# Softmax division moved into the transposing products, with more filler products and new orders, in a fused attention and expert block

### What is the reference?

```python
# token layer: 144 tokens of 64 numbers for each image
Q, K, V = (feat @ w.T + b for w, b in ((wq, bq), (wk, bk), (wv, bv)))
scores = softmax(Q @ K.T / sqrt(64), axis=-1)
h = (scores @ V) @ wo.T + bo
h = concatenate([h, txt], axis=1)              # 272 tokens
# stream block on layernorm(h): tanh and sine phases, cumulative sums, gates, a second norm
h = h + attn(layernorm(h))
# experts on layernorm(h): two of eight, weighted
out = 0
for e in range(8):
    out = out + w_dense[:, e:e+1] * (gelu(x @ W1[e] + b1[e]) @ W2[e] + b2[e])
h = h + out
```

### What does the change do?

`probs_n` no longer multiplies the probabilities. It writes, for each of the four row blocks, a 72x72 diagonal of the reciprocals (identity times reciprocal, 72x288 in all) into a new tile `rdiag`. `probs_t` replaces each transpose by a product of the undivided piece with that diagonal, which turns and divides in one step. TensorE's list has 37 filler products at 29 places in place of 18 at 7. The lists of all engines but the DMA queue's have a new order, and all banks are new. By ScalarE's list the tables are loaded 7 times in place of 9.

```diff
+        rdiag = early(128, 2, 4, SC)
...
                     dve.wait_ge(S["exps"], i + 1)
                     dve.reciprocal(rinv[0:SC, i % 2, :], rsum[0:SC, i % 2, :]).then_inc(S["rowinv"], 1)
                     dve.wait_ge(S["rowinv"], i + 1)
-                    dve.tensor_tensor(probs[0:SC, i % 2, :, :], probs[0:SC, i % 2, :, :],
-                                      rinv[0:SC, i % 2, :].unsqueeze(2).to_broadcast([SC, 4, SI]), ALU.mult)\
+                    if i == 0:
+                        dve.wait_ge(ld["ident"], 16)
+                    if i >= 2:
+                        dve.wait_ge(S["pt_mm"], i - 1)
+                    dve.tensor_tensor(rdiag[0:SC, i % 2, :, :], ident[0:SC, 0:SC].unsqueeze(1).to_broadcast([SC, 4, SC]),
+                                      rinv[0:SC, i % 2, :].unsqueeze(2).to_broadcast([SC, 4, SC]), ALU.mult)\
                         .then_inc(S["pnorm"], 1)
...
-                                ins = pe.transpose(ps[0:SC, bank("scores", i) + h, SI * t + SC * c:SI * t + SC * c + SC],
-                                                   probs[0:SC, i % 2, 2 * h + c, SC * t:SC * t + SC],
-                                                   ident[0:SC, 0:SC])
+                                ins = pe.matmul(ps[0:SC, bank("scores", i) + h, SI * t + SC * c:SI * t + SC * c + SC],
+                                                probs[0:SC, i % 2, 2 * h + c, SC * t:SC * t + SC],
+                                                rdiag[0:SC, i % 2, 2 * h + c, :], start=True, stop=True)
...
     "pe": order("""
-qk:0 qk:1 val:0 scores:0 val:1 qk:2 val:2 scores:1 qk:3 spare:2 scores:2 probs_t:0 spare:3 scores:3 probs_t:1
-spare:3 mix:0 mix:1 val:3 probs_t:2 spare:3 qk:4 probs_t:3 qk:5 h0_t:0 scores:4 qk:6 mix:2 mix:3 spare:3
-scores:5 qk:7 spare:2 ln2_w:0 h0_t:1 probs_t:4 scores:6 probs_t:5 xn_t:0 val:4 val:5 val:6 scores:7 values:0
-mix:4 mix:5 spare:2 h0_t:2 val:7 xn_t:1 probs_t:6 values:1 probs_t:7 hidden:0 hidden:1 hidden:2 phases:0
+qk:0 qk:1 spare:1 scores:0 spare:1 val:0 val:1 qk:2 spare:1 scores:1 spare:1 qk:3 val:2 spare:1 scores:2
+probs_t:0 probs_t:1 spare:1 scores:3 spare:2 qk:4 probs_t:2 val:3 mix:0 mix:1 spare:2 val:4 val:5 h0_t:0
+probs_t:3 spare:1 scores:4 spare:1 qk:5 qk:6 val:6 mix:2 mix:3 spare:1 scores:5 spare:1 qk:7 spare:3 scores:6
+probs_t:4 h0_t:1 spare:2 xn_t:0 probs_t:5 spare:1 scores:7 spare:1 ln2_w:0 mix:4 spare:1 values:0 spare:1
+hidden:0 mix:5 probs_t:6 h0_t:2 spare:1 mix_gate:0 xn_t:1 bias_t:0 probs_t:7 values:1 spare:1 hidden:1 hidden:2
+phases:0 phases:1 spare:2 phases:2 mix:6 spare:1 val:7 content:0 h0_t:3 gate_z:0 mix:7 xn_t:2 h0_t:4 content:1
...
     "act": order("""
-hidden:6 phases:5 phases:6 hidden:7 phases:7 xn2_t:0 route_f:0 recall:2 gate_t:3 gate_h:4 expert:0 expert:1
-trig:5 trig:6 route_t:0 recall:3 expert:2 expert:3 weights_t:0 recall:4 recall:5 recall:6 expert:4 expert:5
-expert:6 expert:7 norm_s:1 norm_s:2 trig:7 expert:8 expert:9 expert:10 expert:11 expert:12 expert:13 expert:14
+trig:3 trig:4 gate_h:4 phases:6 phases:7 gate_t:2 trig:5 recall:2 recall:3 xn2_t:0 route_f:0 expert:0 expert:1
+expert:2 expert:3 expert:4 route_t:0 weights_t:0 gate_t:3 recall:4 recall:5 expert:5 gate_t:4 trig:6 trig:7
+norm_s:1 norm_s:2 expert:6 expert:7 expert:8 expert:9 recall:6 expert:10 expert:11 expert:12 expert:13 expert:14
...
```

More of the change, by code:

```diff
@@ L84 @@
 BANKS = {
[L85 to L108, removed]
[4 rows of a table removed]
-    "expert_out": [(4,), (0,), (7,), (4,), (7,), (6,), (3,), (5,), (7,), (4,), (1,), (5,), (6,), (1,), (6,), (3,),
-        (6,), (7,), (3,), (7,), (3,), (5,), (0,), (7,), (5,), (1,), (7,), (3,), (4,), (5,), (0,), (2,), (4,), (0,),
-        (6,), (2,), (6,), (5,), (0,), (3,)],
@@ L116 @@
-    "finish": [(3,), (2,), (4,), (1,), (7,)],
+    "ln2_w": [(5,)],
+    "qk": [(4, 6), (5, 7), (7, 6), (7, 2), (1, 0), (0, 1), (3, 6), (7, 3)],
+    "val": [(4,), (3,), (3,), (4,), (0,), (1,), (2,), (4,)],
+    "scores": [(0,), (4,), (6,), (2,), (4,), (0,), (6,), (3,)],
+    "mix": [(1,), (5,), (7,), (3,), (2,), (2,), (7,), (6,)],
+    "h0_t": [(7,), (2,), (2,), (7,), (6,)],
+    "xn_t": [(4, 5), (1, 5), (3, 0), (1, 5), (7, 4)],
+    "mix_gate": [(0,), (4,), (1,), (5,), (3,)],
+    "gate_z": [(1,), (4,), (4,), (4,), (6,)],
@@ new lines @@
+    "hidden": [(0,), (0,), (2,), (2,), (2,), (0,), (4,), (6,)],
+    "values": [(5,), (6,), (7,), (0,), (5,), (2,), (0,), (3,)],
+    "content": [(5,), (4,), (1,), (2,), (0,), (1,), (5,), (2,)],
+    "phases": [(4,), (0,), (2,), (0,), (4,), (0,), (5,), (2,)],
+    "memory": [(0,), (4,), (0,), (2,), (6,), (2,), (2,), (4,)],
+    "recall": [(6,), (2,), (0,), (3,), (7,), (4,), (5,), (5,)],
+    "combine": [(6, 3), (3, 7), (1, 0), (0, 2), (7, 6)],
+    "norm_s": [(2,), (6,), (3,), (2,), (1,)],
+    "attn_out": [(2,), (7,), (0,), (0,), (7,)],
@@ new lines @@
+    "xn2_t": [(0, 4), (7, 6), (7, 0), (0, 5), (4, 3)],
+    "route": [(5,), (4,), (0,), (5,), (3,)],
+    "logit_t": [(6,), (1,), (1,), (7,), (6,)],
+    "weights_t": [(2,), (4,), (1,), (7,), (7,)],
+    "bias_t": [(2,)],
+    "expert": [(0,), (4,), (0,), (4,), (2,), (4,), (1,), (4,), (6,), (0,), (0,), (4,), (2,), (6,), (0,), (4,), (6,),
[4 rows of a table added]
+    "expert_out": [(2,), (5,), (7,), (1,), (6,), (3,), (1,), (5,), (4,), (2,), (3,), (6,), (1,), (3,), (0,), (3,),
+        (1,), (6,), (5,), (2,), (7,), (0,), (2,), (0,), (7,), (4,), (1,), (1,), (4,), (2,), (2,), (1,), (3,), (0,),
+        (1,), (6,), (5,), (2,), (6,), (2,)],
@@ L117 @@
+    "finish": [(5,), (4,), (4,), (3,), (1,)],
 }
@@ L121 @@
 FOLD_BANK = 0
-CLOSING = (7, 2, 5)
+CLOSING = (1, 5, 3)
 PIX_LOADS = [16 * (1 + (a < NP // 2 < b)) for a, b in PAIR_SETS]
@@ L136 @@
     "pe": order("""
-qk:0 qk:1 val:0 scores:0 val:1 qk:2 val:2 scores:1 qk:3 spare:2 scores:2 probs_t:0 spare:3 scores:3 probs_t:1
-spare:3 mix:0 mix:1 val:3 probs_t:2 spare:3 qk:4 probs_t:3 qk:5 h0_t:0 scores:4 qk:6 mix:2 mix:3 spare:3
-scores:5 qk:7 spare:2 ln2_w:0 h0_t:1 probs_t:4 scores:6 probs_t:5 xn_t:0 val:4 val:5 val:6 scores:7 values:0
-mix:4 mix:5 spare:2 h0_t:2 val:7 xn_t:1 probs_t:6 values:1 probs_t:7 hidden:0 hidden:1 hidden:2 phases:0
-phases:1 mix:6 mix:7 phases:2 mix_gate:0 h0_t:3 h0_t:4 xn_t:2 mix_gate:1 gate_z:0 bias_t:0 content:0 content:1
@@ new lines @@
+content:2 values:2 spare:1 mix_gate:1 spare:1 hidden:3 memory:0 memory:1 hidden:4 recall:0 recall:1 gate_z:1
+spare:1 mix_gate:2 combine:0 values:3 xn_t:3 content:3 xn_t:4 phases:3 spare:1 phases:4 spare:3 hidden:5
+hidden:6 hidden:7 spare:1 norm_s:0 spare:1 mix_gate:3 phases:5 attn_out:0 mix_gate:4 content:4 gate_z:2 phases:6
+phases:7 memory:2 memory:3 values:4 recall:2 recall:3 xn2_t:0 values:5 route:0 memory:4 expert:0 memory:5
+expert:1 logit_t:0 expert:2 expert:3 expert:4 content:5 content:6 values:6 gate_z:3 gate_z:4 weights_t:0
@@ new lines @@
+recall:4 recall:5 combine:1 combine:2 expert:5 expert_out:0 expert_out:1 expert_out:2 norm_s:1 norm_s:2 expert:6
+expert:7 expert:8 expert:9 memory:6 memory:7 attn_out:1 attn_out:2 content:7 expert_out:3 expert_out:4 recall:6
+expert:10 expert:11 expert:12 expert:13 expert:14 expert:15 expert_out:5 combine:3 xn2_t:1 expert_out:6
+expert_out:7 xn2_t:2 values:7 norm_s:3 route:1 route:2 expert:16 logit_t:1 expert:17 expert:18 expert:19
+expert:20 expert:21 expert:22 expert:23 recall:7 weights_t:1 attn_out:3 logit_t:2 combine:4 expert_out:8
@@ new lines @@
+expert_out:9 expert_out:10 norm_s:4 finish:0 expert:24 expert:25 expert:26 expert:27 expert:28 expert:29
+expert:30 expert_out:11 expert_out:12 expert_out:13 expert_out:14 weights_t:2 attn_out:4 expert:31 expert:32
+expert:33 expert:34 expert:35 expert:36 expert:37 expert:38 expert:39 expert_out:15 expert_out:16 xn2_t:3
+xn2_t:4 expert_out:17 expert_out:18 expert_out:19 route:3 route:4 expert:40 expert:41 expert:42 expert:43
+logit_t:3 logit_t:4 expert:44 expert:45 expert:46 expert:47 expert:48 expert_out:20 expert_out:21 expert_out:22
@@ new lines @@
+expert_out:23 weights_t:3 finish:1 expert:49 expert:50 expert:51 expert:52 finish:2 weights_t:4 expert:53
+expert:54 expert:55 expert_out:24 expert_out:25 expert_out:26 expert:56 expert:57 expert:58 expert:59 expert:60
+expert:61 expert_out:27 expert_out:28 expert_out:29 expert:62 expert:63 expert:64 expert:65 expert:66 expert:67
+expert_out:30 expert_out:31 expert_out:32 expert:68 expert:69 expert:70 expert:71 expert:72 expert:73 expert:74
+expert:75 expert_out:33 expert_out:34 expert_out:35 expert_out:36 expert_out:37 expert:76 expert:77 expert:78
@@ L162 @@
+expert:79 expert_out:38 finish:3 expert_out:39 finish:4
 """),
     "dve": order("""
[L164 to L177, removed]
@@ L178 @@
-expert_out:24 expert_out:25 expert_out:26 expert_out:27 expert_out:28 expert_out:29 expert_out:30 expert_out:31
-expert_out:32 expert_out:33 expert_out:34 expert_out:35 expert_out:36 expert_out:37 expert_out:38 expert_out:39
-finish:3 finish:4
```

(56 more changed lines are left out.)

### What does the profiler show before the change?

One profiled execution on the slowest core, in us unless ns is written; L12 is line 12 of the kernel. 1 busy time (PEld: TensorE's weight loads), 2 busy tenths in 40 slices (PEclk: granted clock), 3 DMA queues, 4 the chain that ended last, 5 costly groups with the idle time before them and its releaser, 6 DMA issues.

```text
span 242.9 us, 4647 instructions
## 1 busy us (share of the span) xinstructions
PE 223.9 (92%) x1563; PEld 131.1 (54%) x1563; DVE 170.1 (70%) x464; ACT 152.1 (63%) x304; POOL 97.6 (40%) x96
## 2 busy tenths in 40 slices
PE   7788979797999878998999999999999999999994
PEld 5667757555787556746565443443334364545443
DVE  2998876999899999998989997372613864033223
ACT  4786997699445595739654925484288091953740
POOL 4000138679302771455643627404820613034241
PEclk9999997999799999999999999999999999999999
DMA  7671000000000000090000086059000047690003
GB/s 186 147 269 55 0 3 0 0 3 0 4 1 0 3 0 3 15 242 10 1 3 0 5 198 152 1 132 221 1 0 0 3 112 155 180 202 0 0 3 66
DMA packets 15239, 14.42 MB, mean 59 GB/s; under 512 B 8528, under 2 KB 13680, under 8 KB 15088
## 3 DMA queue, kind: packets, MB, share of 16 engines
q1 hardware_dynamic: 14240, 13.56, 22.1%
q10 hardware_dynamic: 976, 0.57, 0.8%
HBM read 12.87 MB, written 1.25 MB: 58 GB/s over the span
## 4 chain that ended last, share of the span: by engine, by line
PE 74%; ACT 10%; DVE 8%; issue 4%; DMA 2%; SPq 1%; ACTq 0%; DVEq 0%
PE ps L1284 25%; PE ps L1271 25%; PE ps L1165 3%; PE ps L1176 2%; ACT L544 2%; DMA arena<-in_x_b 2%; PE ps L1189 2%; DVE arena L836 2%; PE ps L1067 2%; PE ps L1099 2%; PE ps L1046 2%; PE ps L1142 1%; PE ps L1057 1%; PE ps L1008 1%; PE ps L1135 1%
## 5 line engine op out<-in xcount | busy, mean ns | idle before, releaser
L705 ACT ACTIVATE arena<-ps,cols 128x768 f32<-128x768 f32 (+1 forms) x80 | 73.2, 990 | 36.4 <-PE ps L1271 31.0
L1271 PE MATMUL ps<-xt,w 64*128 64x384 f32 (+1 forms) x320 | 64.0, 539 | 0.5 <-issue 0.5
L531 POOL TENSOR_TENSOR acc<-acc,scaled 128x384 f32<-128x384 f32 (+1 forms) x34 | 38.0, 1117 | 65.0 <-DVE scaled L980 63.8
L1284 PE MATMUL ps<-arena,w 128*64 128x384 f32 (+1 forms) x320 | 61.3, 533 | 0.0
L980 DVE SCALAR_TENSOR_TENSOR scaled<-ps,b_col,wide 128x384 f32<-128x384 f32 (+1 forms) x34 | 22.4, 669 | 40.0 <-PE ps L1284 38.0
L1271 PEld LDWEIGHTS ps<-xt,w 64*128 64x128 f32 x320 | 29.7, 186 | 27.8 <-issue 14.0
L1284 PEld LDWEIGHTS ps<-arena,w 128*64 128x64 f32 x320 | 21.8, 137 | 35.1 <-issue 29.4
L492 POOL TENSOR_TENSOR rstd<-vare,minus_half 128x6 f32<-128x6 f32 (+1 forms) x15 | 23.8, 1588 | 33.9 <-DVE vare L765 33.8
L519 POOL TENSOR_TENSOR cum<-cum,turn_n 128x544 f32<-128x544 f32 x8 | 11.1, 1389 | 12.6 <-DVE cum L873 12.6
L544 ACT ACT_TABLE_LOAD x9 | 11.5, 1283 | 1.8 <-PEq L1368 1.7
L732 DVE SCALAR_TENSOR_TENSOR arena<-arena,cols 128x108 f32<-128x108 f32 (+1 forms) x36 | 9.2, 311 | 4.8 <-ACT arena L558 4.5
(11 more groups left out here) (166 smaller groups left out, 370.0 us busy)
## 6 DMA issues: line engine op xcount, KB each, us to landing
wide<-rows_of SPq DMA_DIRECT2D x24, 192.0 KB, 4.2
wide<-rows_of SPq DMA_DIRECT2D x16, 256.0 KB, 5.9
w<-in_w SPq DMA_DIRECT2D x1, 1024.0 KB, 5.1
h0s<-in_txt SPq DMA_DIRECT2D x1, 512.0 KB, 5.5
w<-in_w SPq DMA_DIRECT2D x1, 512.0 KB, 6.0
out<-res SPq DMA_DIRECT2D x4, 128.0 KB, 2.8
out<-res SPq DMA_DIRECT2D x5, 96.0 KB, 2.0
arena<-in_x_a SPq DMA_DIRECT2D x2, 144.0 KB, 3.7
```

Of the source, the lines that this page charges most:

```text
L531: pool.tensor_tensor(acc[:, g % 2, 0:128 * GW[g]], acc[:, g % 2, 0:128 * GW[g]], scaled[:, i % 2, 0:128 * GW[g]], ALU.add).then_inc(S["acc ...
L705: act.activation(hidden_e[:, i % HIDDEN, 0:2 * n].rearrange("p (h t) -> p h t", h=2), ps[:, b:b + 2, 0:n], ACT.Gelu, bias=col("b1", 2 * e ...
L1271: ins = pe.matmul(ps[:, bank("expert", i) + h, 0:n], w1[r, c:c + 128], xt[r, GC[g]:GC[g] + n], start=True, stop=True)
L1284: ins = pe.matmul(ps[64 * h:64 * h + 64, bank("expert_out", i), 0:n], w2[:, 2 * (i % E) + j, :], hidden_e[:, (2 * i + j) % HIDDEN, n * h:n ...
```

### What were the times without the change?

| what | value |
| --- | --- |
| time, median of 3 runs | 243.28 us (242.9 to 243.34) |
| the profiled execution: its own time / its span | 244.75 us / 242.9 us |
| granted TensorE clock, mean over the span | 0.986 of full |
| busy: TensorE, VectorE, ScalarE, GpSimd | 223.9, 170.1, 152.1, 97.6 us |
| TensorE busy from 12 to 96 us (sum of the stretches) | 71.94 of 84 us |
| TensorE busy from 110 us to the end | 128.77 of 132.9 us |
| filler products (L1008): instructions, busy | 36 (two for each product), 5.8 us |
| table loads of ScalarE (L544) | 9 of 1283 ns |
| probabilities times reciprocals (L836), 72x576: shortest, median, longest of 8 | 753, 754, 1620 ns |
| transposes of probabilities (L1067), 72x72: instructions, busy | 64 (one for each), 5.5 us |

### What was expected?

TensorE is busy 128.77 of 132.9 us from 110 us on, so gains can come only earlier, where TensorE, VectorE and ScalarE wait in turn. Terms: -1.6 - 1.3 - 1.7 + 2 + 1 = -1.6 us, 241.7 us, between 239.0 and 244.3.

### Faster or slower?

Run time went up by 0.74%.

| | before | after |
| --- | --- | --- |
| time, median of 5 runs each | 242.9 us (241.72 to 243.34) | 244.47 us (244.25 to 245.16) |
| ratio, 95% interval | | 1.0074 (1.0042 to 1.0106) |
| span of the profiled execution | 242.9 us | 242.4 us |
| granted clock of the profiled execution | 0.986 | 1.000 |
| TensorE busy / idle in that span | 223.9 / 19.0 us | 230.5 / 11.9 us |

What follows compares the result with a forecast made beforehand.

Steps and rivals of the forecast that it cites:

- the division: On the front's path: VectorE's halved multiplications save 1.6 us, the products on TensorE add 2 us.
- the 1.3 us for the table loads: Where the experts begin, a 1.28 us load lies in the chain; ScalarE's list has two loads fewer: 1.3 us saved.
- The doubled instructions of the products: On TensorE, two instructions replace each transpose: at least 0.3, perhaps 0.5 us a pair, 2 us for about five pairs.
- The two contended VectorE multiplications: In the chain at 1.58 and 1.63 us; half the elements should save about 0.8 us each, 1.6 together.
- The clock term: Two TensorE stretches granted 0.72 after waits would have saved 1.7 and 1.6 us at full clock; half counted, 1.7 us.
- The fillers: Nineteen more on TensorE put 6 us into 12.1 us of idle time between 12 and 96 us; 1 us reaches the path.
- The strongest way to the other side: Fillers and products fill the front's idle time, clock still falls, 3 us lost net: 245 us; chance of slower 0.26.

### Why was the prediction wrong?

The forecast was 241.7 us, 1.6 us faster than the 243.28 us known then, with at most 244.3 us in its range. Measured were 244.47 us against 242.9, slower by 0.74% (0.42% to 1.06%).

The main cause: the change puts more work on TensorE, and TensorE's own work is on the path that sets the end in the front too. At full clock the kernel before has a span of 240.05 us and the changed one 242.7, so the change costs 2.65 us. The new division alone, put into the kernel before, cost 1.85 us of that (241.9 us at full clock). The last 17 of the 37 fillers cost 1.2 us: without them the changed kernel took 241.5 us at full clock. What is left, the new orders and banks with two table loads fewer and with 20 fillers in place of 18, gave back 0.4 us (241.9 to 241.5), which is within the scatter of those runs. Against these 2.65 us stands the clock. The changed kernel is granted 0.999 or 1.000 in every run, while the kernel before loses some of it in most runs, 1.2 us of span in the 13 of 25 runs at a clock of 0.991 to 0.993, which hold the median. 2.65 - 1.2 = 1.45 us, which is about the measured 1.57.

The step that failed first is the division. The prediction booked it as about even, 2 us more on TensorE against 1.6 us less on VectorE, and by itself it cost 1.85 us. The second is the 1.3 us for the table loads, which together with the new orders show as 0.4 us. Step by step:

- The doubled instructions of the products were to add 2 us, by about 0.4 to 0.5 us for each of five pairs. The direction was right and the size for a pair was near: in the kernel before with the new division alone, a pair took 1.04 to 1.26 us in the chain, against 0.50 to 0.69 us for its transposes. But up to 42 us six pairs stood in that chain already, for 6.93 us in place of the 3.10 us of the five in the chain of the kernel before, so the term was 3.8 us there and not 2: 2.8 us for the longer products of the five pairs, and a sixth pair that came into the chain. At the end 1.85 us were left; how much of the rest the smaller VectorE operations gave back was not traced. Undisturbed, such an operation fell from 0.75 to 0.45 us, which is 0.30 us for a pair against 0.54 to 0.57 us more for its products, so these did not cancel either, as the prediction had them.
- The two contended VectorE multiplications were to save 0.8 us each. With half the elements and the orders of before they saved 0.9 us together and not 1.6: 1.58 and 1.63 us became 1.00 and 1.32, as both still ran beside additions on GpSimd. In the changed kernel, where the new orders keep them clear of GpSimd's additions, they became 0.45 and 0.45. This did not reach the end. VectorE stayed busy for 5.8 to 6.0 us in each stretch of 6 us from 42 to 72 us, and other operations got slower beside GpSimd: the cumulative sums between 40 and 96 us rose from a mean of 1291 to 1470 ns (two of six took 1.80 and 1.85 us, both beside a GpSimd operation), the scaling by the inverse deviation from 701 to 1027 ns. Lines of VectorE in that stretch, of the kernel before and then of the changed one (busy us, mean ns, then idle before them):

```profile
L873 DVE TENSOR_TENSOR_SCAN cum<-ones,y 128x544 f32<-128x544 f32 x5 | 6.5, 1291 | 0.2
...
L780 DVE SCALAR_TENSOR_TENSOR xn<-xn,rstd 128x384 f32<-128x384 f32 (+1 forms) x5 | 3.5, 701 | 0.0
```

```profile
L879 DVE TENSOR_TENSOR_SCAN cum<-ones,y 128x544 f32<-128x544 f32 x6 | 8.8, 1470 | 0.2
...
L782 DVE SCALAR_TENSOR_TENSOR xn<-xn,rstd 128x384 f32<-128x384 f32 (+1 forms) x5 | 5.1, 1027 | 0.0
```

- The table load of 1.28 us ahead of the experts did leave the path: there are 7 loads in place of 9, and TensorE's wait of 1.4 us for a sine behind it is gone. What it was worth by itself was not measured, but it brought 1.3 us only if the new orders, or the first 20 fillers against the 18 of before, lost most of that again: all of them together are the 0.4 us above.
- The clock term was taken too high, and from the wrong run. The prediction read 3.3 us out of two stretches at 0.72 and counted half, 1.7 us. The gain in clock came in full, but that profile was of an execution at 0.986, among the slowest of its kernel, while the median run had lost only about 1.2 us. The gain did not need the added fillers either: with the new division alone, in the orders of before and with their 18 fillers, ten of ten runs had 0.998 to 1.000. In the one profile the change even looks faster (242.4 against 242.9 us of span).
- The fillers were let off with 1 us, by setting 6 us of them against 12.1 us of idle time from 12 to 96 us. The size came out near, as the last 17 cost 1.2 us at full clock, but that was luck, since the reason does not hold. The 19 more added 9.2 us to TensorE's busy time and not 6. With one filler more at each of the 29 places, and the clock unchanged, the kernel took 4.45 us more, 0.15 us for a filler that takes 0.22. The last 17 cost less, 0.07 us each; from 45 to 69 us the chain of the changed kernel runs almost wholly through VectorE, where a filler need not delay anything. Idle time in sum doesn't say where it lies: TensorE's list is in a fixed order, and a filler between two pieces of work that are ready delays all that is behind it. From 9 to 14 us the chain of the changed kernel runs through one filler after another. Lines of it from the other stretch, 45 to 69 us:

```profile
49.42 1.70 DVE xn L782
51.12 1.42 DVE trig L888
...
66.88 2.15 DVE xn L782 x2
```

- The strongest way to the other side was named as products and fillers that fill the idle time, with 245 us. The delay is what happened, 2.65 us at full clock, but the clock did not fall.

That the fillers can't simply be left out was shown as well: without any, the changed kernel took 250.28 us, with TensorE at half clock from 36 to 54 us.

What stays open is the share of the new orders and banks alone. Without fillers their runs lost too much clock to tell (245.43 to 250.75 us at clocks from 0.930 to 0.972). With the new division and the first 20 fillers they took 241.5 us at full clock, the old orders with the new division and 18 fillers 241.9, so no loss by the orders is to be seen there. What the first 20 fillers cost against the 18 of before was not measured either.

### What carries over to other kernels?

Before a gain of clock is priced, look at the clock and span of several runs of the kernel before: one profile may show a loss that the median run doesn't have. Compare kernels at equal clock, and price the clock apart from the work that holds it. Filler products belong only where the chain of waits shows TensorE waiting for another engine; a sum of idle time over a long stretch is no room for them, and a run with one filler more at each place shows what they cost.

### What did the runs show of the hardware?

- The kernel before was granted 0.986 in some runs and 1.000 in others of the same series, with spans from 239.8 to 243.3 us. Of 25 runs eight were granted 0.998 to 1.000, thirteen 0.991 to 0.993 and four 0.986. Which run gets which was not to be told from the traces. The Trainium skill says in "TensorE: Matmul & The Clock Gate", Part 1, of the start of a kernel that the number of its products at the lower clock is "run-variable". Here the loss varies in the same way from run to run, but in the profile of the kernel before it lies at 36 to 42 and at 60 to 66 us (0.72), and the first 12 us are at 1.00.
- A product of 72x72 in float32 is two instructions and a transpose of 72x72 one, with nearly the same time for each: in one pair of either kernel 1.26/16 = 79 ns against 0.70/8 = 88 ns apiece.
- The time that VectorE's dividing operation lost beside GpSimd hardly shrank with it. In the old orders the two contended ones took a mean of 1600 ns at 72x576 and 1164 ns at 72x288, against 754 and 454 ns undisturbed: 846 and 710 ns lost. The Trainium skill says in "SBUF — State Buffer", SBUF: two separate sides, that VectorE and GpSimd share a pair of ports, that a VectorE operation with two inputs in SBUF and a GpSimd operation that reads SBUF can't both have it, and that whichever comes first holds it for its whole instruction while the other waits. For GpSimd's additions of whole groups these runs agree: at 72x576 both operations ended 0.61 us after the end of the GpSimd operation that they had met, at 72x288 0.31 and 0.30 us after it, which is 0.15 us less than either takes alone. So nearly all of each ran behind GpSimd, and the loss goes by where GpSimd's operation ends and not by VectorE's size. It does not hold for every GpSimd operation: in the changed kernel a dividing operation at 39.73 us took 0.45 us, as undisturbed, within the 2.02 us (from 38.19 us) of GpSimd's inverse root of 8 numbers for each partition.
